# Delta rule on Trainium2: the level masks, one row sum and the output statistics change their places

### Which function is being tuned?

```python
def gated_delta_net(h, Wq, Wk, Wv, Wb, Wa, A_log, dt_bias, Wg, o_norm_w, Wo):
    q = l2norm(jax.nn.silu(h @ Wq).reshape(b, s, H, DK))
    k = l2norm(jax.nn.silu(h @ Wk).reshape(b, s, H, DK))
    v = jax.nn.silu(h @ Wv).reshape(b, s, H, DV)
    beta = jax.nn.sigmoid(h @ Wb)
    g = -jnp.exp(A_log) * jax.nn.softplus(h @ Wa + dt_bias)
    alpha = jnp.exp(g)
    def step(Sst, inp):
        q_t, k_t, v_t, a_t, b_t = inp
        Sst = Sst * a_t[..., None, None]
        kv = jnp.einsum('bhd,bhde->bhe', k_t, Sst)
        delta = (v_t - kv) * b_t[..., None]
        Sst = Sst + jnp.einsum('bhd,bhe->bhde', k_t, delta)
        o_t = jnp.einsum('bhd,bhde->bhe', q_t, Sst) * scale
        return (Sst, o_t)
...
    o = rms_norm(o) * o_norm_w * jax.nn.silu(gate)
    return o.reshape(b, s, H * DV) @ Wo
```

### What does the change do?

GpSimd waits for both halves of level 0 before it makes its first mask. The sum over the first half of the squares (four tiles) of the next head now stands in VectorE's program in front of the delta's subtractions; the second half's sum stays behind them. The statistics of the mixed values (`bn_stats`, eight per head) move from the end of a head to the next head, behind its level 0 and its attention product.

```diff
@@ -2075,6 +2075,7 @@
                                                ALU.mult).then_inc(s["weighed"], 1)
                         all_tiles = lambda m: m.unsqueeze(1).broadcast_to([P, TILES, SEQ])
                         at("lower", 2)
+                        at("level0", 2)
                         for l in range(1, LV + 1):
                             pool.tensor_tensor(blocks(CC[l]), blocks(LL), all_tiles(level(l)), ALU.mult)\
                                 .then_inc(s["masked"], 1)
@@ -2099,11 +2100,12 @@
                     col = lambda a: a.broadcast_to([P, TILES, P])
                     c = Chain(dve, s["vec"])
 
+                    def sum_squares(h, n):
+                        waits(dve, h)("squared", n + 1)
+                        c.mark(dve.tensor_reduce(RS[:, 4 * n:4 * n + 4, :], SQ2[:, 4 * n:4 * n + 4], AX.X, ALU.add))
+
                     def row_weights(h):
-
-                        for n in range(2):
-                            waits(dve, h)("squared", n + 1)
-                            c.mark(dve.tensor_reduce(RS[:, 4 * n:4 * n + 4, :], SQ2[:, 4 * n:4 * n + 4], AX.X, ALU.add))
+                        sum_squares(h, 1)
                         c.join()
                         c.step(dve.tensor_scalar(RS, RS, 1e-6, None, ALU.add))
                         dve.reciprocal(RR[h % 2], RS).then_inc(s["inverted"], 1)
@@ -2121,6 +2123,13 @@
                             waits(dve, h)("out", g + 1)
                             x = XR[:, 4 * g:4 * g + 4, :].rearrange("p t f -> p (t f)")
                             dve.tensor_tensor(x, x, PS[:, 4 + g, :], ALU.add).then_inc(s["added"], 1)
+
+                    def mixed_stats(h):
+                        for g in range(2):
+                            waits(dve, h)("mixed", g + 1)
+                            for t in range(4 * g, 4 * g + 4):
+                                c.mark(dve.bn_stats(stats[:, t, :], square(4 + g, t)))
+                        c.join()
 
                     def mean_squares(h):
                         for t in range(TILES):
@@ -2159,6 +2168,8 @@
                         at("inner", 1)
                         dve.tensor_tensor(AT.rearrange("p (g f) -> p g f", g=2), PS[:, 6:8, 0:256],
                                           DA.rearrange("p (g f) -> p g f", g=2), ALU.mult).then_inc(s["attn"], 1)
+                        if h > 0:
+                            mixed_stats(h - 1)
                         at("level0", 2)
                         at("xcopied", 2)
                         for l in range(1, LV):
@@ -2186,22 +2197,20 @@
                                 normalize_out(h - 1, 1)
                         if h > 0:
                             add_out(h - 1)
+                        if more:
+                            sum_squares(h + 1, 0)
                         for g in range(2):
                             at("vmade", g + 1)
                             dve.tensor_tensor(half(ZZ, g), half(ZZ, g), PS[:, 4 + g, :], ALU.subtract).then_inc(s["delta"], 1)
                         if more:
                             row_weights(h + 1)
 
-                        for g in range(2):
-                            at("mixed", g + 1)
-                            for t in range(4 * g, 4 * g + 4):
-                                c.mark(dve.bn_stats(stats[:, t, :], square(4 + g, t)))
-                        c.join()
-
                     dve.memset(EPS, 1e-6)
                     table_decays(dve, s)
+                    sum_squares(0, 0)
                     row_weights(0)
                     all_heads(dve, head)
+                    mixed_stats(H - 1)
                     mean_squares(H - 1)
                     out_factors(H - 1)
                     for g in range(2):
```

### Where does the old version spend its time?

How to read it: one execution, slowest core, us unless ns; L and a number is a source line. 1 busy time by engine, 2 the same in 40 slices (tenths; PEclk the granted TensorE clock), 3 DMA queues, 4 the chain that set the end, 5 groups by cost and what they waited for, 6 DMA issues and landing times. The chain is left out here.

```text
span 1460.2 us, 32576 instructions
## 1 busy us (share of the span) xinstructions
PE 1135.6 (78%) x13668; PEld 765.6 (52%) x13668; DVE 776.9 (53%) x2064; ACT 548.9 (38%) x960; POOL 301.6 (21%) x278
## 2 busy tenths in 40 slices
PE   3788899898897777785368867948898889978852
PEld 2456444365664444554254524926676767775621
DVE  5757333475664444366034774434556555564767
ACT  3445332244452222353233501325444444523540
POOL 0220000022020000020430204615444443420200
PEclk8899899999998999998689999969999999999985
DMA  5400576200000000003210034230000000000000
GB/s 206 139 2 3 137 195 184 68 1 2 2 2 1 2 1 2 1 2 122 69 56 1 2 98 128 64 110 2 2 2 2 2 2 2 2 2 1 2 0 15
DMA packets 31266, 59.80 MB, mean 41 GB/s; under 512 B 4456, under 2 KB 19432, under 8 KB 30768
## 3 DMA queue, kind: packets, MB, share of 16 engines
q1 hardware_dynamic: 25872, 46.52, 10.9%
q10 hardware_dynamic: 2688, 6.70, 1.2%
q0 software_dynamic: 2560, 4.49, 1.0%
HBM read 52.42 MB, written 9.77 MB: 43 GB/s over the span
## 5 line engine op out<-in xcount | busy, mean ns | idle before, releaser
L293 PE MATMUL PS<-identb,onesb 128*128 128x512 bf16 x467 | 134.8, 432 | 95.0 <-PEq L166 44.5
L680 POOL TENSOR_TENSOR BIG<-KT,CS 128x512 f32<-128x512 f32 x64 | 64.4, 1039 | 492.0 <-SPq L166 464.0
L293 PEld LDWEIGHTS PS<-identb,onesb 128*128 128x128 bf16 x467 | 46.4, 108 | 157.2 <-issue 92.7
L774 DVE TENSOR_REDUCE BIG<-PS 128x16 f32<-128x1024 f32 x64 | 78.4, 1225 | 67.0 <-PE PS L721 65.2
L820 ACT ACTIVATE BIG<-BIG 128x1024 f32<-128x1024 f32 x64 | 67.7, 1057 | 71.1 <-DVE BIG L775 71.1
L1531 DVE TENSOR_TENSOR BIG<-BIG 128x1024 f32<-128x1024 f32 x32 | 39.2, 1226 | 80.8 <-ACT BIG L1523 68.2
L747 PE MATMUL PS<-VD,BIG 128*64 128x18 f32 x2048 | 71.9, 212 | 12.0 <-ACT BIG L814 11.2
L775 DVE TENSOR_TENSOR BIG<-PS,BIG 128x1024 f32<-128x1024 f32 x64 | 78.4, 1224 | 2.2
L747 PEld LDWEIGHTS PS<-VD,BIG 128*64 128x64 f32 x2048 | 67.1, 138 | 23.0 <-issue 19.1
L814 ACT ACTIVATE BIG<-PS 128x512 f32<-128x512 f32 x128 | 69.6, 594 | 20.3 <-PE PS L734 18.9
L734 PE MATMUL PS<-CS,BIG 128*128 128x128 f32 x512 | 68.9, 278 | 0.9 <-ACT BIG L820 0.9
(11 more groups left out here) (443 smaller groups left out, 2419.8 us busy)
## 6 DMA issues: line engine op xcount, KB each, us to landing
BIG<-gates_dram SPq DMA_DIRECT2D x64, 256.0 KB, 4.3
BIG<-L2f_w_dram SPq DMA_DIRECT2D x48, 128.0 KB, 3.4
WT<-weights_dram ACTq DMA_DIRECT2D x1, 4685.5 KB
BIG<-L0f_w_dram SPq DMA_DIRECT2D x16, 256.0 KB, 3.3
BIG<-L1f_w_dram SPq DMA_DIRECT2D x16, 256.0 KB, 5.8
BIG<-L3a_w_dram SPq DMA_DIRECT2D x1, 2048.0 KB, 7.7
xs_dram<-slots_dram SPq DMA_DIRECT2D x1, 1300.0 KB, 12.1
EXTRA<-xs_dram SPq DMA_DIRECT2D x15, 81.2 KB, 2.1
```

The source lines that it names most:

```text
L293: pe.matmul(PS[:, bank, :].rearrange("p (r k) -> p r k", r=4), onesb[:, :], identb[:, :].unsqueeze(1).broadcast_to([P, 4, P]), start=True, ...
L680: pool.tensor_tensor(KM[t], KT[:, t * P:(t + 1) * P].unsqueeze(1).broadcast_to([P, GROUPS, P]), cst("gmask").unsqueeze(2).broadcast_to([P, ...
L774: c.step(dve.tensor_reduce(m, S, AX.X, ALU.max))
```

### How long did it take before?

| | before |
| --- | --- |
| median of three runs | 1462.64 us |
| the profiled execution | 1462.17 us, span 1460.2 us, mean granted clock 0.919 |
| TensorE matmul busy | 1135.6 us (78%) |
| VectorE busy | 776.9 us (53%) |
| ScalarE busy | 548.9 us (38%) |
| GpSimd busy | 301.6 us (21%) |
| busy from 990 to 1310 us | TensorE 284.19, VectorE 184.54, ScalarE 148.64, GpSimd 137.35 us |
| subtractions of the delta (L2191), 16 | first starts at 1030.8 us, last at 1303.1 us |
| level 0 on VectorE (L2157, L2158), 16 each | medians 862 and 1198 ns, minima 415 and 1196 ns |

### What did the forecast say?

A chain between VectorE, TensorE and ScalarE, from one head's end to the next's level 2, was taken to set the pace. 2.3 less 0.5 gives 1.8 us in seven heads, plus some 1.7, about 14: 1448 us, range 1442 to 1457.

### What happened to the run time?

New time over old: 0.9843, so faster.

| | before | after |
| --- | --- | --- |
| median | 1462.57 us (1459.06 to 1464.17, 4 runs) | 1439.48 us (1434.74 to 1443.11, 4 runs) |
| ratio | | 0.9843, 95% interval 0.9808 to 0.9879 |
| profiled execution | 1462.17 us, span 1460.2, clock 0.919 | 1441.09 us, span 1439.2, clock 0.921 |
| last subtraction of the delta, second half, starts | 1303.09 us | 1282.23 us |
| from there to the end of the span | 157.1 us | 157.0 us |

The kernel is 23.1 us faster by the medians, and 21.0 us by the two spans. After the eight heads nothing has moved. In the code of after, L2166 and L2167 are level 0 (before: L2157, L2158), L2080 the masks (L2079), L2183 and L2189 the subtractions of the levels (L2172, L2178), L2138 to L2140 the mean squares (L2129 to L2131), L2204 the delta's subtractions (L2191).

The account below looks back on a forecast made before the run.

Parts of the forecast that it names:

- the chain of waits: From one head's end to the next's level 2, waits passing between VectorE, TensorE and ScalarE were said to set the pace.
- the sum, 1.8 us in seven heads and 1.7 in the first: Across eight heads: 2.3 us won less 0.5 given back in seven, some 1.7 in the first, about 14 us.
- Level 0 and mask 1: Level 0 shrinks to about 1.7 us; level 1's first product waits for mask 1, starting 3.0 us after level 0 begins.
- take turns, one instruction each: At level 0, VectorE and GpSimd seem to alternate instructions, so a step takes 1.20 us instead of 0.42.
- The lower part: Before level 0, moving half the sums and the statistics gains about 0.6 us, capped by the Gram products' end.
- Given back: The mean squares' three small steps meet GpSimd's work, up to 3 us, mostly hidden by TensorE; 0.5 us lost per head.
- The feared path: Mean squares' small steps and root delay levels 2 and 3 beyond the 2.3 us won: 1470 us; slower 0.03.

### Why was the prediction wrong?

The prediction was 1448 us, range 1442 to 1457; measured were 1439.48. Its direction was right, and so was the chain of waits that it shortened. Its sum lacked a term.

**The main cause of the measured gain** is that GpSimd's masks no longer run beside level 0 of VectorE. With this wait of GpSimd alone the kernel took 1445.37 us against 1463.62, 18.3 us less, where the whole change gave 23.1. The gain has two shares, both opened by a shorter passage from one head's delta to the next head's level 1: a shorter chain, and a TensorE clock that no longer falls in the heads.

Inside the eight heads the two traces differ by 25.03 us: 21.44 us between the first and the last delta (271.37 against 249.93), and 3.59 in head 0, from its lower part to its delta (32.06 against 28.47). With the order of before and only idle TensorE time filled with products that nobody reads, these two are 263.93 and 30.14 us. So 9.36 us of the 25.03 are TensorE's clock and 15.67 are the shorter chain.

The spans differ by 21.0 us only, as 4.2 us were lost ahead of the heads. The head block began 2.7 us later (981.6 and 984.3 us). Then it took 1.5 us longer to head 0's lower part, which is TensorE's clock again: behind a pause of 3.55 us (1.85 before) it fell in the projections of head 0, and eight products took 5.47 us there instead of the 3.94 of all four other traces (the granted clock was 0.50 from 992.3 to 994.3 us). The code ahead of the block is the same in both; in the profiled run of GpSimd's wait alone that block began at 996.3 us, so this start varies by itself.

**The step that failed: the sum, 1.8 us in seven heads and 1.7 in the first, with no term for TensorE's clock.** Before, the clock fell to 1.2 GHz behind level 0 in five of those seven heads and in the first, and each fall cost 1.43 to 1.55 us (40.27 or 40.38 against 38.83; 32.42 against 30.99 in the last), 1.9 in the first. The trace of before held this: heads of two lengths, 38.83 and 40.3, with a mean clock of 1.00 and 0.96. I took one head's timeline, an undisturbed one, for all eight. With ten extra products per head in TensorE's idle time, and nothing else changed, the clock stayed at 1.00 in all heads and the kernel took 1453.15 us against 1463.62.

The Trainium skill, page "TensorE: Matmul & The Clock Gate", section "A second HAM failure mode: psum-queue depth-cycling", tells of a kernel whose frequent short pauses between groups of matmuls make the clock swing. The trace agrees: the pauses before were 1.34, 0.32 and 1.78 us, with 1.15 and 0.68 us of products between them.

**Level 0 and mask 1: right.** With GpSimd held back, four steps of 0.42 us were expected, 0.41 to 0.43 came; the first product of level 1 was put 3.0 us behind the start of level 0 and came 2.96 behind it (1224.91 less 1221.95), with 4.68 before. The prediction had VectorE and GpSimd take turns, one instruction each. This is borne out by GpSimd's wait alone (steps of level 0 at 0.42 us, kernel at 1445.37 against 1463.62 us) and by the change without that wait (1.20 to 1.31 us, kernel at 1452.62).

The Trainium skill, page "SBUF — State Buffer", section "Who interferes with whom", says that a VectorE instruction with two inputs in SBUF and a GpSimd instruction that reads SBUF contend for one shared read port, which is an exclusive lock. The trace agrees: the step with one input in PSUM beside GpSimd's work, the attention product (678 ns in all eight heads before), was not stretched, while the steps of level 0, with two inputs in SBUF, were (1.20 to 1.31 us for 0.42).

**The lower part: the reading was wrong, the size a little low.** About 0.6 us was expected from moving one sum and the statistics, with the end of all 32 Gram products (1236.65 us) as the limit. From the end of the statistics (1237.07) that limit leaves 0.42 us, not 0.6. It is no limit either, as the first half of the lower part needs only the first half of these products: after, it starts at 1221.14 us, and the 32 products run from 1220.41 to 1221.56. The lower part starts 0.87 us sooner and, alone, the two moves give 0.73 us per head. The statistics fit behind level 0: VectorE still idles 1.09 us ahead of the first subtraction of level 1.

**Given back: about as expected.** It was expected that the three small steps of the mean squares would meet GpSimd's work, and that this would cost 0.5 us per head. They grew from 0.27, 0.17 and 0.17 us to 0.84, 1.01 and 1.01 and took the lead from 2.41 to 0.17 us at level 2. The products for the next head's decays run on TensorE there, 1.89 us that used to stand between levels 2 and 3 and now run during the wait, so 1.94 us are left at level 3 and at the next delta: 0.47 us lost. The feared path, levels 2 and 3 late by more than was won, did not come.

**At one clock the sum was right within 1.4 us.** 14.3 us were added up for the shorter chain and 15.7 measured: 1.94 us for 1.8 in six heads, 2.39 in the last, 1.67 in the first. With the clock's 9.4 us it would have been near 1439 us. That this meets the median so closely is partly luck: the chain gave more than the sum had, 4.2 us were lost ahead of the heads in the profiled run, and the four runs spread from 1434.74 to 1443.11 us.

### What carries over to other kernels?

When one head of a loop has been read, compare the lengths of all of them first. Two lengths with two granted clocks mean that TensorE's clock is a term of its own, and that it must be asked whether the change touches the passage ahead of the fall. A wait that keeps GpSimd off while VectorE does a short chain on SBUF operands can pay even where another engine then waits for GpSimd: here 1.22 us per head at full clock, though TensorE waits 0.50 us. But small dependent steps of VectorE beside a row of GpSimd instructions cost about one such instruction each here, 0.84 to 1.01 us for steps of 0.17.

### What did the runs show of the hardware that was not expected?

Steps of 8 columns, 0.17 us alone, took 1.01 us each beside GpSimd's masks of 1.07 us. TensorE's granted clock fell behind a passage without one long pause, 2.56 us busy in six, but not in every head of the same shape. Behind the first head it fell in five of seven steps before and in two of seven with only the sum and the statistics moved. It fell in no head of the other three kernels, whose pauses there were shorter in sum, behind the first head: 0.62 and 0.50 us in the changed kernel, 1.34 and 0.50 with GpSimd's wait alone, 0.28, 0.41 and 0.38 with the extra products. What decides between two heads with the same pauses was not tried, and each kernel has one trace, so how often the clock falls in other runs is not shown.
